# A decoder step in seven stages: where the first routed expert's weights are loaded and split, and where a stage's semaphores are cleared

## The chip, the cores and the metric

The kernel runs on one core of one Trainium2 chip. The metric is the device time of the whole program in microseconds (us), the median of some runs. A core has five engines that run side by side and meet only by semaphores: TensorE (PE in the profile; its weight loads are PEld), VectorE (DVE), ScalarE (ACT), GpSimd (POOL) and SyncE (SP, which here only issues DMAs). A "q" behind a name (POOLq, SPq) is that engine's own sequencer: branches, drains, semaphore instructions, DMA issues.

## The reference, cut to what matters

Two decoder layers over x of 4 x 512 tokens, 512 wide. Each of six sublayers is `x = x + f(layernorm(x))`. The change touches the boundaries between all of them, and above all the third, a mixture of experts over 2048 tokens:

```python
scores = sigmoid(x @ gate_w)                    # 2048 x 32
topk_w, topk_i = top_k(scores, 6)
topk_w = topk_w / (sum(topk_w) + 1e-20)
g = einsum('td,edf->tef', x, wg)                # 32 experts, 512 -> 192
u = einsum('td,edf->tef', x, wu)
routed = einsum('tef,efd,te->td', silu(g) * u, wd, combine)   # combine: topk_w at topk_i, else 0
shared = silu(x @ sg) * (x @ su) @ sd           # 512 -> 384 -> 512
x = x + routed + shared
```

The kernel computes only the chosen experts of each token.

## The kernel before

The program is seven stages, one after the other: phase_a (linear attention), phase_b (cross attention of the first layer), phase_c (gate, routing and shared experts), phase_r (routed experts), phase_d (combining of the routed rows, then attention), phase_e (cross attention), phase_f (last sublayer). Each stage is one `nc.Block()`: every engine has its own list of instructions, with its waits written out by hand; there is no planner. A Block ends with a drain on each engine and a barrier of all five. Behind it `core.end_phase()` (line 105) runs: GpSimd clears the stage's semaphores (line 107: a drain that carries the range of semaphores to be reset, then one range clear), and a second barrier of all engines follows (line 109). Only then does the next stage begin.

phase_c. SyncE loads the gate, some tables, and the weights of two shared experts one after the other into `c_up_raw` and `c_down_raw` (lines 1100 to 1107). ScalarE rounds them to the high part (`split`, line 1146), VectorE subtracts to get the low part (line 1309). All products are three matmuls: high by high, high by low, low by high. Once the slots are known, GpSimd scatters the normalized rows of each tile to `x_slots` in DRAM, 96 indirect DMAs (line 1118), and waits for all of them (line 1121). TensorE does the shared experts meanwhile.

phase_r. The slots are sorted by expert and padded to tiles of 128 rows; 127 tiles ("units") are computed always, with the expert of each read from a register (line 1587). The inputs give expert 0 three units, expert 1 four, expert 2 three. SyncE loads the rows of a unit (line 1493, ring of 4) and stores its results (line 1498). GpSimd loads raw weights of an expert by five DMAs (lines 1520 to 1524; 384, 384, 256, 128 and 128 KB, the last 64 rows of `wd` being loaded twice) into one of two raw buffers, splits them itself (lines 1537 to 1543: two casts, three subtractions) into one of four kept copies, and counts `w_done`. At the start it issues the ten DMAs of experts 0 and 1, then clears a padding (`memset` of `r_down_lo`, line 1528), which counts `padded`. TensorE waits for `padded` before its first transpose (line 1635), transposes unit 0 (line 1595), then unit 1, and then does `up` of unit 0 (lines 1598 to 1611), which waits for the split rows of unit 0 (`xt_done`) and for `w_done` of its expert. From then on each unit is: transpose of the hidden rows of the last unit, transpose of the next unit's rows, `up`, `down` of the last unit. ScalarE takes out the transposes (line 1554) and does the silu, VectorE the low parts (line 1659), the gating and the results.

phase_d. GpSimd gathers the six expert rows of each token (96 indirect DMAs, line 1784), does a small reciprocal root for each tile (`root`), and four for the next stage (`next_root`, lines 1795 to 1800), of which the last two wait for the end of the stage.

Of the kernel before, what the change touches and what calls it, by code (L numbers as in the profile page):

```python
# [16 lines left out]
F32 = mybir.dt.float32  # L17
# [63 lines left out]
class Core:  # L81


    def __init__(self, nc, ctx):
        self.nc, self.ctx, self.inner, self.sems = nc, ctx, ctx, []
# [19 lines left out]
    def end_phase(self):  # L105

        self.nc.clear_and_free_semaphores(self.sems)
        self.sems = []
        self.nc.all_engine_barrier()
        self.inner = self.ctx  # L110

# [19 lines left out]
def phase_a(core, routing, x, ctx_in, ident, wq, wk, wv, wo, rms_w, cos_t, sin_t, qdec_t, kdec_t, dmask_t, rc_t, own_t):  # L131
# [4 lines left out]
    with inner:  # L136
# [104 lines left out]
        with nc.Block() as block:  # L241
# [141 lines left out]
            def _(pool):  # L383
# [62 lines left out]
                for t in range(NT):  # L446
# [11 lines left out]
                    for i in chunks_at(t):  # L458
                        pool.wait_ge(magic_done, i + 1)
                        nc.gpsimd.tensor_tensor(c_rows[:, i % 4], c_rows[:, i % 4], c_magic[:, i % 2], ALU.add).then_inc(c_added, 1)  # L460
                        pool.wait_ge(c_added, i + 1)
                        nc.gpsimd.tensor_tensor(c_rows[:, i % 4], c_rows[:, i % 4], c_magic[:, i % 2], ALU.subtract).then_inc(c_rounded, 1)

# [275 lines left out]
def phase_b(core, routing):  # L739
# [4 lines left out]
    with inner:  # L744
# [40 lines left out]
        with nc.Block() as block:  # L785
# [8 lines left out]
            def _(pool):  # L794
# [6 lines left out]
                for p in range(PAIRS):  # L801
# [3 lines left out]
                    nc.gpsimd.tensor_tensor(pair_rows(p), pair_rows(p), magic[:, p % 2], ALU.subtract).then_inc(rounded, 1)  # L805

# [208 lines left out]

def clear_slots(sp, routing, cleared):
# [11 lines left out]
def phase_c(core, routing, gate_w, wg, wu, wd, tabs):  # L1028
# [3 lines left out]
    with inner:  # L1032
# [34 lines left out]
        up_raw = sb("c_up_raw", [P, EC, 2 * F])  # L1067
        down_raw = sb("c_down_raw", [FR, FC, E])
# [25 lines left out]
        with nc.Block() as block:  # L1094
            @block.sync
            def _(sp):
# [11 lines left out]
                sp.wait_ge(down_loaded, 16 * SHARED)  # L1108

            @block.gpsimd  # L1110
            def _(pool):
# [319 lines left out]
def phase_r(core, routing, wg, wu, wd):  # L1431
# [3 lines left out]
    with inner:  # L1435
# [9 lines left out]
        up_raw = sb("r_up_raw", [P, RAW, EC, 2 * F])  # L1445
        down_raw = sb("r_down_raw", [P, RAW, 2, E])
# [18 lines left out]
        padded = sem("r_padded")  # L1465
# [20 lines left out]
        with nc.Block() as block:  # L1486
            @block.sync
            def _(sp):
# [17 lines left out]
                for at in range(3):  # L1506
                    load_rows(Unit(at))
# [7 lines left out]
            def _(pool):  # L1515
                def load(x):
                    r = x % RAW
                    if x >= RAW:
                        pool.wait_ge(w_done, x - RAW + 1)
                    pool.dma_start(up_raw[:, r, :, 0:F], chunked(wg[x])).then_inc(w_loaded[r], 16)  # L1520
                    pool.dma_start(up_raw[:, r, :, F:2 * F], chunked(wu[x])).then_inc(w_loaded[r], 16)
                    pool.dma_start(down_raw[:, r, 0], wd[x, 0:P]).then_inc(w_loaded[r], 16)
                    for half in range(2):
                        pool.dma_start(down_raw[F1 * half:F1 * (half + 1), r, 1], wd[x, P:F]).then_inc(w_loaded[r], 16)

                for x in range(RAW):
                    load(x)
                nc.gpsimd.memset(down_lo[F1:P, :, 1].bitcast(F32), 0.0).then_inc(padded, 1)  # L1528
                pool.wait_ge(padded, 1)
                for x in range(NX):  # L1530
# [5 lines left out]
                    pool.wait_ge(w_loaded[r], 80 * (x // RAW + 1))  # L1536
                    nc.gpsimd.tensor_copy(up_hi[:, k], up_raw[:, r]).then_inc(w_hi_done, 1)
                    nc.gpsimd.tensor_copy(down_hi[:, k], down_raw[:, r]).then_inc(w_hi_done, 1)
                    pool.wait_ge(w_hi_done, 2 * x + 1)
                    nc.gpsimd.tensor_tensor(up_lo[:, k], up_raw[:, r], up_hi[:, k].bitcast(F32), ALU.subtract)  # L1540
                    pool.wait_ge(w_hi_done, 2 * x + 2)
                    nc.gpsimd.tensor_tensor(down_lo[:, k, 0], down_raw[:, r, 0], down_hi[:, k, 0].bitcast(F32), ALU.subtract)
                    nc.gpsimd.tensor_tensor(down_lo[0:F1, k, 1], down_raw[0:F1, r, 1], down_hi[0:F1, k, 1].bitcast(F32), ALU.subtract)\  # L1543
                        .then_inc(w_done, 1)
                    if x + RAW < NX:
                        load(x + RAW)

            @block.scalar
            def _(act):
# [25 lines left out]

                xt(Unit(0))
# [4 lines left out]
            def _(pe):  # L1581
# [54 lines left out]
                x_transpose(Unit(0))  # L1636
                load_expert(Unit(0))
# [18 lines left out]
            def _(dve):  # L1656
# [36 lines left out]

                xt(Unit(0))
# [17 lines left out]
def phase_d(core, routing, w_qkv, w_out):  # L1712
# [4 lines left out]
    with inner:  # L1717
# [54 lines left out]
        with nc.Block() as block:  # L1772
# [6 lines left out]
            def _(pool):  # L1779
# [26 lines left out]
                for n in range(NT):  # L1806
# [249 lines left out]
def phase_e(core, ctx_in, tabs):  # L2056
# [4 lines left out]
    with inner:  # L2061
# [113 lines left out]
        with nc.Block() as block:  # L2175
# [7 lines left out]
            def _(pool):  # L2183
# [28 lines left out]
                for u in range(UNITS + 3):  # L2212
# [5 lines left out]
                    if u >= 3 and ending(u - 3) is not None:  # L2218
                        add_rows(ending(u - 3))

# [230 lines left out]
def phase_f(core, conv_t, wq, wk, wv, wg, router_t, w_out, tabs, out):  # L2451
# [5 lines left out]
    with inner:  # L2457
# [79 lines left out]
        with nc.Block() as block:  # L2537
# [19 lines left out]
            def _(pool):  # L2557
# [40 lines left out]
                for k in range(NT + LATE):  # L2598
# [4 lines left out]
                    if k + 1 < NT:  # L2603
                        rotate(k + 1)

# [336 lines left out]
    core.end_phase()  # L2942

# [33 lines left out]
def build(nc, a, out):  # L2977
    with ExitStack() as ctx:
# [5 lines left out]
        phase_b(core, routing)  # L2984
        phase_c(core, routing, a["L0_ffn_gate_w"], a["wg_all"], a["wu_all"], a["wd_all"], a)
        phase_r(core, routing, a["wg_all"], a["wu_all"], a["wd_all"])
        phase_d(core, routing, a["qkv_t"], a["proj_t"])
# [38 lines left out]
```

## Time and profile before

| | us |
|---|---|
| median of 3 runs | 2039.81 (2038.74 to 2041.6) |
| the profiled execution, its own time | 2039.64 |
| its span, first to last instruction | 2037.7 |
| mean granted clock of TensorE, share of full | 0.919 |

The page's table of engines:

```profile
PE 1726.7 (85%) x10987; PEld 1382.1 (68%) x10988; DVE 1262.9 (62%) x2352; ACT 760.1 (37%) x1942; POOL 1060.2 (52%) x1009
```

The page then cuts the span in 40 slices of 50.9 us and gives each engine's busy tenths in each:

```profile
PE   5999994867994999999999578874999998588994
POOL 4455573413777999888930276612233330656440
PEclk9999996888996999999999789996899999699997
```

The thirteenth digit of PE, a 4, is the slice from 611 to 662 us, which has the boundary between phase_c and phase_r in it. Times in all rows are us from the start of the span; durations after "x" counts are nanoseconds where the view says so.

### The profile page before, as it was taken

The numbers are of one execution on the slowest core, as the hardware profiler recorded it, in microseconds if no ns is written. First come the engines' busy times: TensorE is split into PE (matmuls) and PEld (weight loads), VectorE is DVE, ScalarE is ACT, GpSimd is POOL, SyncE is SP. The second block draws the span as 40 slices with busy tenths as digits, with TensorE's granted clock in tenths as the row PEclk, the third lists the DMA queues.
The fourth block names the chain that finished last, engine by engine and source line by source line (L and its number), as shares of the span: only waits on it lengthen the run. The fifth ranks groups of instructions, "written<-read, shape, count | busy, mean of one in ns | idle before, by whom it ended". The sixth has DMA issues, their size and how long they took to land. (4 is left out here: it accounts for less than half of the span.)

```text
span 2037.7 us, 34076 instructions
## 1 busy us (share of the span) xinstructions
PE 1726.7 (85%) x10987; PEld 1382.1 (68%) x10988; DVE 1262.9 (62%) x2352; ACT 760.1 (37%) x1942; POOL 1060.2 (52%) x1009
## 2 busy tenths in 40 slices
PE   5999994867994999999999578874999998588994
PEld 4777783656983999999999444433667666477773
DVE  6555665876221555666666469973676776478775
ACT  3234436732111323233333234432555555434431
POOL 4455573413777999888930276612233330656440
PEclk9999996888996999999999789996899999699997
DMA  7961002012555777677744454412000000300000
GB/s 286 395 247 37 22 17 78 21 52 78 210 209 156 239 234 250 228 234 237 234 139 135 169 155 124 124 31 84 2 2 2 2 2 2 105 6 16 21 16 26
DMA packets 105794, 235.63 MB, mean 116 GB/s; under 512 B 12849, under 2 KB 17585, under 8 KB 105521
## 3 DMA queue, kind: packets, MB, share of 16 engines
q1 hardware_dynamic: 72400, 132.50, 18.8%
q0 software_dynamic: 28160, 92.30, 14.4%
q10 hardware_dynamic: 5088, 8.84, 1.2%
q8 instruction: 98, 1.61, 0.3%
q14 instruction: 48, 0.39, 0.1%
HBM read 133.46 MB, written 100.14 MB: 115 GB/s over the span
## 5 line engine op out<-in xcount | busy, mean ns | idle before, releaser
L1607 PE MATMUL bank<-r_up_hi,r_xt_hi 128*128 x508 | 182.9, 360 | 10.1 <-POOL r_down_lo L1543 10.1
L1609 PE MATMUL bank<-r_up_lo,r_xt_hi 128*128 x508 | 171.8, 338 | 0.0
L1608 PE MATMUL bank<-r_up_hi,r_xt_lo 128*128 x508 | 171.4, 337 | 0.0
L2246 ACT ACTIVATE e_prob<-bank,e_neg_top 128x128 f32<-128x128 f32 (+3 forms) x256 | 131.7, 525 | 100.6 <-DVE e_neg_top L2398 90.8
L2398 DVE TENSOR_REDUCE e_neg_top<-bank 128x2 f32<-128x256 f32 (+3 forms) x128 | 104.1, 823 | 66.7 <-PE bank L2309 64.4
L1674 DVE TENSOR_TENSOR r_ht_lo<-bank,r_ht 128x128 fp32r<-128x128 f32 x127 | 37.0, 291 | 164.7 <-ACT r_ht L1566 164.7
L1118 POOL DMA_INDIRECT x_slots<-c_xn,c_slot_i x96 | 93.8, 978 | 82.6 <-DVE c_slot_i L1364 53.7
L1784 POOL DMA_INDIRECT d_picked<-y_slots,c_slot_i x96 | 106.4, 1109 | 27.9 <-issue 27.9
L2319 PE MATMUL bank<-ident,e_prob 128*128 128x128 f32 x640 | 106.8, 288 | 12.1 <-DVEq L2420 4.5
L1566 ACT CAST r_ht<-bank 128x256 fp32r<-128x256 f32 x127 | 47.4, 373 | 181.4 <-PE bank L1617 181.4
L1540 POOL TENSOR_TENSOR r_up_lo<-r_up_raw,r_up_hi 128x1536 fp32r<-128x1536 f32 x32 | 111.8, 3493 | 0.0
L1560 ACT ACTIVATE r_act_g<-bank 128x192 f32<-128x192 f32 x127 | 42.1, 332 | 180.1 <-PE bank L1609 180.1
L1607 PEld LDWEIGHTS bank<-r_up_hi,r_xt_hi 128*128 128x128 f32 x508 | 96.6, 190 | 10.6 <-issue 10.5
L1931 PE MATMUL bank<-d_wq,d_xt 128*128 128x384 f32 x256 | 91.6, 514 | 13.5 <-ACT d_xt L1841 11.1
L1659 DVE TENSOR_TENSOR r_xt_lo<-bank,r_xt_hi 128x512 fp32r<-128x512 f32 x127 | 87.8, 691 | 23.3 <-ACT r_xt_hi L1554 19.5
L1980 DVE SCALAR_TENSOR_TENSOR x_sb<-d_picked,c_weight,x_sb 128x512 f32<-128x512 f32 x96 | 72.3, 753 | 41.5 <-DMA d_picked<-y_slots,c_slot_i 38.6
L1608 PEld LDWEIGHTS bank<-r_up_hi,r_xt_lo 128*128 128x128 f32 x508 | 96.9, 191 | 0.0
L1609 PEld LDWEIGHTS bank<-r_up_lo,r_xt_hi 128*128 128x128 f32 x508 | 96.2, 189 | 0.0
L1595 PE MATMUL bank<-ident,r_rows 128*128 128x128 f32 x508 | 77.4, 276 | 18.3 <-POOL r_down_lo L1528 18.3
L2319 PEld LDWEIGHTS bank<-ident,e_prob 128*128 128x128 f32 x640 | 69.5, 144 | 27.9 <-ACT e_prob L2246 21.4
L71 PE MATMUL bank<-f_w_hi,f_xt_hi 128*128 128x512 f32 x192 | 81.6, 425 | 7.5 <-DVE f_xt_lo L2809 7.5
L1683 DVE COPY r_y<-bank 128x512 f32<-128x512 f32 x127 | 86.4, 680 | 0.9 <-PE bank L1633 0.9
(389 smaller groups left out, 5248.6 us busy)
## 6 DMA issues: line engine op xcount, KB each, us to landing
r_rows<-x_slots SPq DMA_DIRECT2D x127, 256.0 KB, 3.3
y_slots<-r_y SPq DMA_DIRECT2D x127, 256.0 KB, 2.6
x_slots<-c_zeros SPq DMA_DIRECT2D x15, 2048.0 KB, 19.1
r_up_raw<-in_wg_all_dram POOLq DMA_DIRECT2D x32, 384.0 KB, 4.1
r_up_raw<-in_wu_all_dram POOLq DMA_DIRECT2D x32, 384.0 KB, 4.6
r_down_raw<-in_wd_all_dram POOLq DMA_DIRECT2D x32, 256.0 KB, 4.9
r_down_raw<-in_wd_all_dram POOLq DMA_DIRECT2D x64, 128.0 KB, 5.9
rounded_context<-a_w_raw ACTq DMA_DIRECT2D x16, 256.0 KB, 2.0
```

Source lines behind the costliest of these rows:

```text
L1118: nc.gpsimd.indirect_dma_start(out=routing.x_slots, out_offset=bass.IndirectOffsetOnAxis(ap=routing.slot[:, t, k:k + 1], axis=0), in_=xn[: ...
L1540: nc.gpsimd.tensor_tensor(up_lo[:, k], up_raw[:, r], up_hi[:, k].bitcast(F32), ALU.subtract)
L1607: nc.tensor.matmul(out, xt_hi[:, u.slot(2), c], hi, start=c == 0, stop=False)
L1608: nc.tensor.matmul(out, xt_lo[:, u.slot(2), c], hi, start=False, stop=False)
L1609: last = nc.tensor.matmul(out, xt_hi[:, u.slot(2), c], up_lo[:, k, c, :].rearrange("p a n -> p (a n)"), start=False, stop=c == EC - 1)
L1659: nc.vector.tensor_tensor(xt_lo[:, u.slot(2)], bank[u.slot(2)][:].rearrange("p (c n) -> p c n", c=EC), xt_hi[:, u.slot(2)].bitcast(F32), A ...
L1683: nc.vector.tensor_copy(y[:, r], bank[6 + u.slot(2)][:]).then_inc(y_done, 1)
L1784: nc.gpsimd.indirect_dma_start(out=picked[:, n % RING, k], out_offset=None, in_=routing.y_slots, in_offset=bass.IndirectOffsetOnAxis(ap=ro ...
L1931: last = nc.tensor.matmul(bank[2 + half][:, 0:HALF], xt[:, n % 2, e], wq[:, e, HALF * half:HALF * (half + 1)], start=e == 0, stop=e == EC - 1)
L2246: nc.scalar.activation(prob[:, u % 2, j, 0:cols], bank[j][:, 0:cols], ACT.Exp, bias=neg_top[:, PLACE[t] % 4, h:h + 1], accum_out=total[:, ...
L2319: last = nc.tensor.transpose(bank_of("p", u, i)[:, at:at + P], prob[:, u % 2, j, k * P:(k + 1) * P], core.ident[:])
L2398: nc.vector.tensor_reduce(neg_top[:, PLACE[t] % 4, h:h + 2], psum[:, j:j + 2, 0:cols], AX.X, ALU.max, negate=True)\
```

## The change

Semaphores: `end_phase` no longer clears nor has a barrier; it only hands the list to `clear_used`, which GpSimd's instruction list of the next stage calls: at its end in phase_b, phase_r and phase_f, behind the last scatter and ahead of the wait for it in phase_c, behind the loop over tiles and ahead of the last two `next_root` in phase_d, in the middle (unit 32 of 64) in phase_e. After phase_f the clear and one barrier stay as they were.

Weights: expert 0's raw weights are loaded by SyncE in phase_c, behind the splits of the shared experts, into buffers that outlive the stage. In phase_r ScalarE and VectorE split them first thing. SyncE loads expert 1's, between the rows of unit 0 and of unit 1. GpSimd begins with the memset and with expert 1's split; the load of expert 2 stands between its casts and its subtractions.

```diff
     def end_phase(self):
-        self.nc.clear_and_free_semaphores(self.sems)
-        self.sems = []
-        self.nc.all_engine_barrier()
+        self.used, self.sems = self.sems, []
         self.inner = self.ctx
+    def clear_used(self):
+        if self.used:
+            self.nc.clear_and_free_semaphores(self.used)
+        self.used = []
...
 # Routing
+    def reserve(self, core):
+        self.up_raw = core.sb("c_up_raw", [P, EC, 2 * F])
+        self.down_raw = core.sb("c_down_raw", [P, 2, E])
...
 # phase_c, SyncE
-                sp.wait_ge(down_loaded, 16 * SHARED)
+                sp.wait_ge(up_done, SHARED)
+                sp.dma_start(up_raw[:, :, 0:F], chunked(wg[0])).then_inc(up_loaded, 16)
+                sp.dma_start(up_raw[:, :, F:2 * F], chunked(wu[0])).then_inc(up_loaded, 16)
+                sp.wait_ge(down_done, SHARED)
+                sp.dma_start(routing.down_raw[:, 0], wd[0, 0:P]).then_inc(down_loaded, 16)
+                for half in range(2):
+                    sp.dma_start(routing.down_raw[(F - P) * half:(F - P) * (half + 1), 1], wd[0, P:F]).then_inc(down_loaded, 16)
+                sp.wait_ge(up_loaded, 32 * (SHARED + 1))
+                sp.wait_ge(down_loaded, 16 * (SHARED + 3))
...
 # phase_c, GpSimd
+                core.clear_used()
                 pool.wait_ge(scattered, 16 * NT * TOPK)
...
 # phase_r; load(queue, x, loaded) is the five DMAs of before, on the queue it is given
 # SyncE
-                for at in range(3):
+                load_rows(Unit(0))
+                load(sp, 1, second_loaded)
+                for at in range(1, 3):
                     load_rows(Unit(at))
 # GpSimd
-                for x in range(RAW):
-                    load(x)
                 nc.gpsimd.memset(down_lo[F1:P, :, 1].bitcast(F32), 0.0).then_inc(padded, 1)
                 pool.wait_ge(padded, 1)
-                for x in range(NX):
+                for x in range(1, NX):
...
+                    if x == 1:
+                        pool.wait_ge(second_loaded, 80)
+                    else:
+                        pool.wait_ge(w_loaded[r], 80 * (x // RAW))
                     (the two casts)
+                    if x == 1:
+                        load_next(RAW)          # waits for first_split, then load(pool, 2, ...)
                     (the three subtractions)
                     if x + RAW < NX:
-                        load(x + RAW)
+                        load_next(x + RAW)      # waits for w_done of the expert before, as load did
+                core.clear_used()
 # ScalarE, ahead of xt(Unit(0))
+                nc.scalar.copy(up_hi[:, 0], routing.up_raw[:]).then_inc(first_hi, 1)
+                nc.scalar.copy(down_hi[:, 0], routing.down_raw[:]).then_inc(first_hi, 1)
 # TensorE, behind x_transpose(Unit(0))
+                pe.wait_ge(first_split, 1)
+                pe.sem_inc(w_done, 1)
 # VectorE, ahead of xt(Unit(0))
+                dve.wait_ge(first_hi, 1)
+                nc.vector.tensor_tensor(up_lo[:, 0], routing.up_raw[:], up_hi[:, 0].bitcast(F32), ALU.subtract)
+                dve.wait_ge(first_hi, 2)
+                nc.vector.tensor_tensor(down_lo[:, 0, 0], routing.down_raw[:, 0], down_hi[:, 0, 0].bitcast(F32), ALU.subtract)
+                nc.vector.tensor_tensor(down_lo[0:F1, 0, 1], routing.down_raw[0:F1, 1], down_hi[0:F1, 0, 1].bitcast(F32), ALU.subtract)\
+                    .then_inc(first_split, 1)
...
 # phase_d, GpSimd
+                core.clear_used()
                 next_root(2)
                 next_root(3)
 # phase_e, GpSimd, in the loop over u
+                    if u == UNITS // 2:
+                        core.clear_used()
...
 # behind phase_f
     core.end_phase()
+    core.clear_used()
+    nc.all_engine_barrier()
```

## Rows read from the trace of the kernel before

**Rows 1.** Windows, phase_r: start:end, length, busy per engine, PEclk, DMA share, GB/s.

```profile
620.80:1150.40 529.60, 504.78 (x2921) 460.63 (x2921) 299.83 (x762) 151.80 (x381) 370.95 (x321) 0.97 0.65 206
```

**Rows 2.** Waits, 600 to 660 us: total us, times, longest.

```profile
PE bank L1607 <- POOL r_down_lo L1543: 10.1, 1, 10.1
```

**Rows 3.** Timeline, start of phase_r: start, us, engine, line, what [idle before].

```profile
620.82 11.18 SPq L1493 DMA_DIRECT2D r_rows<-x_slots  x6
...
627.82 1.80 POOL L1528 MEMSET r_down_lo<- 64x2048 f32 x1
629.67 1.97 PE L1595 MATMUL bank<-ident,r_rows 128*128 128x128 f32 x8 [18.25 <-POOL r_down_lo L1528]
...
633.27 1.46 POOL L1537 CAST r_up_hi<-r_up_raw 128x1536 fp32r<-128x1536 f32 x1 [3.65 <-DMA r_down_raw<-in_wd_all_dram]
...
640.28 1.25 POOL L1543 TENSOR_TENSOR r_down_lo<-r_down_raw,r_down_hi 64x512 fp32r<-64x512 f32 x1
641.74 0.68 PE L1607 MATMUL bank<-r_up_hi,r_xt_hi 128*128 x1 [10.10 <-POOL r_down_lo L1543]
```

**Rows 4.** Timeline, PE and POOL: `up` of units 2 and 3, expert 1's last subtraction.

```profile
652.98 0.42 PE L1607 MATMUL bank<-r_up_hi,r_xt_hi 128*128 x1
656.87 0.42 PE L1607 MATMUL bank<-r_up_hi,r_xt_hi 128*128 x1
...
652.04 1.29 POOL L1543 TENSOR_TENSOR r_down_lo<-r_down_raw,r_down_hi 64x512 fp32r<-64x512 f32 x1
```

**Rows 5.** Timeline, phase_c: the splits of the second shared expert.

```profile
449.78 1.48 ACT L1148 CAST c_up_hi<-c_up_raw 128x1536 fp32r<-128x1536 f32 x1 [1.20 <-DMA c_up_raw<-in_wu_all_dram]
451.17 1.04 ACT L1150 CAST c_down_hi<-c_down_raw 96x1024 fp32r<-96x1024 f32 x1
454.08 1.74 DVE L1311 TENSOR_TENSOR c_up_lo<-c_up_raw,c_up_hi 128x1536 fp32r<-128x1536 f32 x1
455.74 1.21 DVE L1313 TENSOR_TENSOR c_down_lo<-c_down_raw,c_down_hi 96x1024 fp32r<-96x1024 f32 x1
```

**Rows 6.** SyncE's issues (timeline); landings (DMA view, line of `r_rows`): us from issue.

```profile
444.85 0.37 SPq L1103 DMA_DIRECT2D c_up_raw<-in_wg_all_dram  x1
445.98 0.33 SPq L1107 DMA_DIRECT2D c_down_raw<-in_wd_all_dram  x1
...
c_down_raw<-in_wd_all_dram SPq DMA_DIRECT2D x1, 384.0 KB, 5.0
...
d_wq<-in_qkv_t_dram SPq DMA_DIRECT2D x1, 1536.0 KB, 8.2
d_wo<-in_proj_t_dram SPq DMA_DIRECT2D x1, 1024.0 KB, 14.0
...
DMA to landing us min/median/max: 3.0/3.0/3.0
```

**Rows 7.** Sequencer instructions by line: count, ns min/median/max, first and last start.

```profile
L1094 POOLq DRAIN  x1: 7892/7892/7892, 612.0 to 612.0; - x1
L1094 SPq EVENT_SEMAPHORE  x1: 17/17/17, 620.1 to 620.1; - x1
...
L1772 POOLq DRAIN  x1: 7901/7901/7901, 1395.2 to 1395.2; - x1
...
L107 POOLq DRAIN  x7: 93/103/162, 325.3 to 2037.0; - x7
```

**Rows 8.** Waits of SyncE's sequencer, whole span: us, times, longest.

```profile
SPq L109 <- PEq L109: 4.1, 7, 0.8
```

**Rows 9.** Timeline of POOL: the last scatter of phase_c; the last gather, phase_d's end.

```profile
609.08 0.96 POOL L1118 DMA_INDIRECT x_slots<-c_xn,c_slot_i  x1 [0.30 <-issue]
...
1330.09 1.27 POOL L1784 DMA_INDIRECT d_picked<-y_slots,c_slot_i  x1 [0.30 <-issue]
...
1393.71 0.20 POOL L1798 TENSOR_SCALAR x_rstd<-d_e_var 128x4 f32<-128x4 f32 x1 [36.07 <-ACT d_square L1870]
```

**Rows 10.** Windows with the granted clock (behind POOL's column): phase_c's and phase_r's rise.

```profile
444.00:446.00 2.00, 2.00 (x7) 1.58 (x6) 2.00 (x3) 0.00 (x0) 0.00 (x0) 0.60 0.08 6
...
650.00:651.00 1.00, 1.00 (x6) 1.00 (x6) 0.07 (x1) 0.00 (x0) 1.00 (x2) 0.79 0.12 43
```

More of the change, by code:

```diff
@@ L84, in __init__ @@
     def __init__(self, nc, ctx):
-        self.nc, self.ctx, self.inner, self.sems = nc, ctx, ctx, []
+        self.nc, self.ctx, self.inner, self.sems, self.used = nc, ctx, ctx, [], []
         self.psum = ctx.enter_context(nc.psum_tensor("bank", [P, 8, 512], F32))
@@ L1066, in phase_c @@
         first_f = sb("c_first_f", [1, NX])
-        up_raw = sb("c_up_raw", [P, EC, 2 * F])
-        down_raw = sb("c_down_raw", [FR, FC, E])
+        up_raw, down_raw = routing.up_raw, routing.down_raw[0:FR]
         up_hi = sb("c_up_hi", [P, SHARED, EC, 2 * F], F32R)
@@ L1444, in phase_r @@
         xt_lo = sb("r_xt_lo", [P, 2, EC, P], F32R)
-        up_raw = sb("r_up_raw", [P, RAW, EC, 2 * F])
-        down_raw = sb("r_down_raw", [P, RAW, 2, E])
+        up_raw = [routing.up_raw, sb("r_up_raw", [P, EC, 2 * F])]
+        down_raw = [routing.down_raw, sb("r_down_raw", [P, 2, E])]
         up_hi = sb("r_up_hi", [P, KEPT, EC, 2 * F], F32R)
@@ L1464, in phase_r, with load @@
         y_ps, y_done, kept_free = sem("r_y_ps"), sem("r_y_done"), sem("r_kept_free")
-        padded = sem("r_padded")
+        padded, first_hi, first_split, second_loaded = sem("r_padded"), sem("r_first_hi"), sem("r_first_split"), sem("r_second_loaded")
+        def load(queue, x, loaded):
+            r = x % RAW
+            queue.dma_start(up_raw[r][:, :, 0:F], chunked(wg[x])).then_inc(loaded, 16)
+            queue.dma_start(up_raw[r][:, :, F:2 * F], chunked(wu[x])).then_inc(loaded, 16)
+            queue.dma_start(down_raw[r][:, 0], wd[x, 0:P]).then_inc(loaded, 16)
+            for half in range(2):
+                queue.dma_start(down_raw[r][F1 * half:F1 * (half + 1), 1], wd[x, P:F]).then_inc(loaded, 16)
         def run(eng, step):
@@ L1515, in _, with load_next @@
             def _(pool):
-                def load(x):
-                    r = x % RAW
-                    if x >= RAW:
+                def load_next(x):
+                    if x == RAW:
+                        pool.wait_ge(first_split, 1)
+                    else:
                         pool.wait_ge(w_done, x - RAW + 1)
[L1520 to L1524, printed above, removed]
-                for x in range(RAW):
-                    load(x)
+                    load(pool, x, w_loaded[x % RAW])
                 nc.gpsimd.memset(down_lo[F1:P, :, 1].bitcast(F32), 0.0).then_inc(padded, 1)
                 pool.wait_ge(padded, 1)
-                for x in range(NX):
+                for x in range(1, NX):
                     r, k = x % RAW, x % KEPT
@@ L1535, in _ @@
                         pool.sem_inc(kept_free, 1)
[L1536 to L1543, printed above, removed]
+                    if x == 1:
+                        pool.wait_ge(second_loaded, 80)
+                    else:
+                        pool.wait_ge(w_loaded[r], 80 * (x // RAW))
+                    nc.gpsimd.tensor_copy(up_hi[:, k], up_raw[r][:]).then_inc(w_hi_done, 1)
+                    nc.gpsimd.tensor_copy(down_hi[:, k], down_raw[r][:]).then_inc(w_hi_done, 1)
+                    if x == 1:
+                        load_next(RAW)
+                    pool.wait_ge(w_hi_done, 2 * x - 1)
+                    nc.gpsimd.tensor_tensor(up_lo[:, k], up_raw[r][:], up_hi[:, k].bitcast(F32), ALU.subtract)
+                    pool.wait_ge(w_hi_done, 2 * x)
+                    nc.gpsimd.tensor_tensor(down_lo[:, k, 0], down_raw[r][:, 0], down_hi[:, k, 0].bitcast(F32), ALU.subtract)
+                    nc.gpsimd.tensor_tensor(down_lo[0:F1, k, 1], down_raw[r][0:F1, 1], down_hi[0:F1, k, 1].bitcast(F32), ALU.subtract)\
                         .then_inc(w_done, 1)
                     if x + RAW < NX:
-                        load(x + RAW)
+                        load_next(x + RAW)
+                core.clear_used()
             @block.scalar
@@ L2219, in _ @@
                         add_rows(ending(u - 3))
+                    if u == UNITS // 2:
+                        core.clear_used()
             @block.scalar
@@ L2604, in _ @@
                         rotate(k + 1)
+                core.clear_used()
             @block.scalar
@@ L2942, in phase_f @@
     core.end_phase()
+    core.clear_used()
+    nc.all_engine_barrier()
 def constants():
@@ L2984, in build @@
         phase_b(core, routing)
+        core.inner = early = ExitStack()
+        routing.reserve(core)
         phase_c(core, routing, a["L0_ffn_gate_w"], a["wg_all"], a["wu_all"], a["wd_all"], a)
         phase_r(core, routing, a["wg_all"], a["wu_all"], a["wd_all"])
+        early.close()
         phase_d(core, routing, a["qkv_t"], a["proj_t"])
```

## The prediction, made before the changed kernel ran

> **What bounds the kernel now.** I read the page's slices first, for where TensorE falls off; then the windows by stage; then the waits and the timeline around the dip; then the sequencers' own instructions at the boundaries. In phase_r TensorE is busy 504.78 of 529.60 us [rows 1]. So a gain inside the stage can come only from the 24.8 us in which it is not, and most of them lie at the start: the waits show TensorE's first `up` 10.1 us behind GpSimd's last subtraction for expert 0 [rows 2], and the timeline shows the rest [rows 3]. SyncE issues the first rows at 620.82. GpSimd has ten load instructions ahead of the memset at 627.82, and TensorE's first transposes, at 629.67, had waited for that memset. Expert 0's weights are there at 633.27, the split runs to 641.53, and the first `up` starts at 641.74. The other stages' first steps are not touched, but all have the boundary: SyncE's sequencer waited 4.1 us in seven barriers of line 109, 0.8 at most [rows 8]. The boundary of phase_c ends 8 us late for another reason, a GpSimd drain of 7.9 us, and so does that of phase_d [rows 7]; both are priced below.
>
> The profiled execution took 2039.64 us with a span of 2037.7; the median of the runs is 0.17 above it. All terms are differences within this execution.
>
> **Boundaries: semaphores cleared later, one barrier less.** Removed between two stages are GpSimd's reset drain and range clear and the second barrier. For phase_c to phase_r the Block's barrier lets SyncE go at 620.1 [rows 7] and it issues its first DMA of the next stage at 620.82 [rows 3]: 0.7 us. For the seven, SyncE's waits alone are 4.1 us; the last, after phase_f, stays as it is, about 0.6, and each has some 0.05 to 0.1 us of drain and release beside the wait. So six boundaries are worth 3.5 + 6 x 0.07 = 3.9 us, of which 0.7 belong to the start of phase_r and are counted there: 3.2 us for the other five. Every stage starts with its own first loads or small operations and none of them was prepared during the clear, so all of the 3.2 reaches the end.
>
> The clears come back on GpSimd, at 0.1 us a drain and a clear of the same order [rows 7]. In phase_b, phase_r and phase_f they stand behind its last work. In phase_c they stand behind the last scatter (609.08 + 0.96) and before a wait which holds until about 611.8 anyway, as the Block's drain begins at 612.0. In phase_d, what is queued behind is the root that then sat 36.07 us waiting for ScalarE [rows 9]. In phase_e they are within GpSimd's slack; if that cover failed, each costs 0.3 to 0.5 us. I take 0.
>
> **Start of phase_r.** I take 620.15 as the release.
>
> Memset: first on GpSimd now, 620.2 to 622.0 (1.80, rows 3). It no longer holds TensorE.
>
> Expert 0's split, at the durations of the same sizes in phase_c [rows 5]: ScalarE 1.48 + 1.04, so high parts at 621.7 and 622.7; VectorE 1.74 from 621.7 to 623.4, then the down part, 1.21 as one instruction, now two, so 1.3 to 1.4: `first_split` at 624.8. Its weights landed in phase_c: 1280 KB issued near 456, where [rows 5] the shared splits end, 150 us ahead of the stage's end; hidden.
>
> Rows of unit 0: 620.2 + 3.0 as the landing beside it says [rows 6] = 623.2; four transposes take half of the 1.97 us of eight [rows 3], so 624.2; ScalarE 0.6 and VectorE 0.7 more, behind their split work: `xt_done` at 625.5.
>
> Rows of unit 1: the new order puts expert 1's five DMAs between the rows of unit 0 and of unit 1 on SyncE's queue, and TensorE transposes unit 1 before `up` of unit 0. In the trace before, a row load issued beside GpSimd's weight loads landed in 3.0 us [rows 6]; but those weights were on the other queue. Two big loads on SyncE's queue, issued back to back, landed one behind the other: `d_wq` after 8.2 us and `d_wo` after 14.0 [rows 6]. I take the rows as queued. A shared expert of three times 384 KB on SyncE took from 444.85 to 445.98 + 5.0 = 450.98, 6.1 us [rows 6]. Expert 1 has 128 KB more, and the rows ahead of it and behind it 256 KB each; taking some 2 us of the 6.1 as start and landing, 1152 KB flow in 4 us, so these 640 KB add 0.4 + 0.8 + 0.8 us. Unit 1's rows land at 620.2 + 6.1 + 2.0 = 628.3, its transposes end at 629.3, and `up` of unit 0 starts there. Everything else is ready by 625.5. Against 641.74 that is 12.4 us.
>
> The Trainium skill, "DMA: Bandwidth & Descriptors", section on queues, rings and completion order, says that each DMA engine takes turns between queue rows but consumes the descriptors of one row in ring order. By that rule the 3.0 us landing holds only for loads on different rows and the start is 629.3; without it, 625.5. No row here has a small load behind a big one on SyncE's queue.
>
> Bounds of this term: at the one end unit 1's rows land as fast as before (3.0 us), and `xt_done` of unit 0 sets the start, 625.5, a gain of 16.2. At the other end all 1792 KB come at the pace of `d_wq`, 1536 KB in 8.2 us with gathers beside it [rows 6]: 9.6 us, so 629.8 and a start at 630.8, a gain of 10.9. I take 12.4, as its row is nearest in size and queue.
>
> **Is something else late then?** Expert 1. Its weights land at about 627.5 (620.2 + 0.8 + 6.1 + 0.4). GpSimd's split of one expert took 633.27 to 641.53, 8.3 us, and between casts and subtractions stand now five load instructions: ten took 620.8 to 627.8 [rows 3], so 3.5 us. It is ready at 639.3. Unit 3 is the first that needs it: in the trace its `up` came 656.87 - 641.74 = 15.1 us after that of unit 0 [rows 3, 4], so at 644.4. Slack 5.1 us (before: 653.33 against 656.87, 3.5), and with three or four units of 3.9 us [rows 4] for each expert, GpSimd's split and loads, 11.8 us, keep up. The rows of unit 2 land with 1 us more.
>
> The clock: TensorE ran its first units at 1.2 GHz until about 650.4 [rows 10], and will again, since it idles from 611 on. `up` of unit 0 to that of unit 2 took 11.24 us where full speed gives 2 x 3.89 = 7.8 [rows 3, 4], so 8.7 us at the low level cost 3.5, 0.4 us lost for each. In phase_c the rise came only between 444 and 446 [rows 10], some 11 us after the first matmuls. I take the same price as before, with 1.5 us to either side.
>
> **The sum.** 12.4 + 3.2 = 15.6 us; 2039.64 - 15.6 = 2024.0 us, and by the median 2024.2. Its own range is 2019.5 (start at 625.5, clock 0.7 us better) to 2027.1 (start at 630.8, clock 1.5 worse).
>
> **Rivals.**
>
> 1. The late drain goes away too. GpSimd's Block drain took 7.892 us in phase_c and 7.901 in phase_d, the two stages with 96 indirect DMAs, in phase_d 64 us after the last gather; a drain right behind it takes 0.1 [rows 7, 9]. If it is bookkeeping that the first drain after such DMAs pays, then the reset drain, now ahead of it, pays it under the 36.07 us wait of phase_d, and from 610.04 on in phase_c. Then phase_d ends 7.8 us earlier and phase_c, 610.04 + 7.9 + 0.4 against 619.9, 1.6 us: 9.4 more, 2014.7 us. For it: one drain after another is cheap. Against: line 107's drain is of its own form, with a range to reset, and has stood only behind a Block's drain, so its 0.1 us says nothing of what it does there.
>
> 2. Unit 1's rows are not held up, or TensorE is not held by them: 625.5, 3.8 us more, 2020.3 us. For it the 3.0 us row, against it `d_wq` and `d_wo`.
>
> 3. The start is gained only in part: unit 1's rows or expert 1 come much later. Expert 1 costs something only if it lands after 632.6; at 633.3, where expert 0 landed before, it costs 0.7. With both and a late clock, gains of 4 to 11 us: 2029 to 2036. Should the first weights not have been the bound at all, only the boundaries' 3.9 would be left, 2035.7; the 10.10 us idle with its releaser [rows 3] speaks against that.
>
> 4. Slower: the clock. TensorE's work at the start is now cut into pieces: four transposes at 623, four at 628, then `up`. If the grant did not rise where it did, each us at 1.2 GHz loses 0.4. To lose the whole 15.6 it would have to stay low 39 us longer than before; 60 us longer gives 2048. For it: the rise in phase_c needed 11 us though TensorE was busy. Against: from `up` of unit 0 on the work is the same as before.
>
> **How the numbers follow.** Forecast 0.60; rival 1 0.20; rival 2 0.08; rival 3 0.08; rival 4, and any new stall of its size, 0.04. The point is the forecast's, 2024.1, between its two readings. The range takes in rival 1 with a us to spare, 2013, and ends at 2028.5; outside are most of rival 3 and rival 4. Changes under 0.2%, 4 us, are about what a measurement here can't tell from none: faster by more 0.93, within 0.03, slower 0.04.
>
> **What would show it.** Right: no instruction of line 109's kind between stages, each first DMA 0.1 us behind the Block's release; the first `up` 9.1 us behind the release of phase_c, with unit 1's transposes right ahead of it and a wait for `r_rows` ahead of those; no wait of `up` of unit 3 for GpSimd; phase_r some 11.7 us shorter from its first instruction; drains of 7.9 us in the Blocks of phase_c and phase_d. Wrong: those drains short (rival 1), `up` at 5.4 us behind the release (2), TensorE idle before unit 3 (3), a granted clock of 0.5 beyond 645 (4).

## The result: 2007.3 us, 32 us less than before

The changed kernel takes 2007.32 us (median of 4 runs, 2003.15 to 2008.37) against 2039.73 us of the kernel before beside it (2038.74 to 2041.6): a ratio of 0.9836, with a 95% interval of 0.9819 to 0.9853. The forecast was 2024.1 with a range of 2013.0 to 2028.5. The direction was right, the size half of what came: 32.4 us, not 15.6.

The page of the changed kernel, its engines and the slices of TensorE:

```profile
PE 1727.1 (86%) x10987; PEld 1382.7 (69%) x10988; DVE 1266.2 (63%) x2355; ACT 762.6 (38%) x1944; POOL 1046.7 (52%) x994
...
PE   5989995776997999999999578876999998688994
```

The instructions of TensorE are the same, and its busy time too; what went is idle time. The best first cut is the time between the moments at which the Block's barrier lets SyncE go, stage by stage (read from each Block's `EVENT_SEMAPHORE` of SPq, as the row of line 1094 in [rows 7]). All profiles stand in the table; the second number is how long TensorE's clock was at its low level in the stage.

```
us (of them at 1.2 GHz)   a            b            c            r            d            e            f
before                    325.2 (31)   102.9 (41)   192.0 (45)   529.7 (31)   253.5 (66)   328.9 (42)   304.7 (72)
before_again              325.8 (31)   102.5 (38)   191.9 (41)   529.0 (31)   254.1 (73)   328.9 (42)   304.8 (72)
after                     327.8 (31)   102.2 (41)   181.7 (31)   514.8 (10)   246.8 (65)   329.6 (50)   302.1 (70)
after_again               326.1 (27)   102.1 (41)   181.3 (31)   514.6 (13)   246.2 (59)   326.6 (39)   302.6 (70)
w_only                    328.5 (34)   103.0 (41)   192.1 (45)   515.3 (14)   254.2 (73)   327.8 (41)   302.5 (70)
s_only                    327.9 (34)   102.4 (41)   181.7 (31)   529.5 (28)   245.9 (65)   329.6 (46)   302.0 (70)
s_early                   325.8 (34)   100.8 (38)   190.1 (37)   526.9 (25)   252.2 (68)   329.7 (46)   302.0 (70)
s_half                    325.7 (34)   100.8 (38)   187.1 (34)   526.1 (24)   247.7 (67)   327.5 (41)   302.2 (70)
b_reset                   328.2 (31)   102.4 (38)   182.0 (34)   528.9 (28)   245.9 (55)   330.2 (44)   304.5 (72)
b_plain                   331.0 (41)   103.1 (41)   188.1 (34)   526.6 (25)   246.0 (58)   330.1 (44)   304.6 (72)
rows_first                323.6 (27)   102.2 (41)   181.6 (31)   514.7 (7)    245.8 (61)   329.7 (46)   303.0 (71)
rows_first_late2          327.1 (34)   100.7 (38)   182.3 (31)   511.9 (13)   246.5 (63)   330.7 (50)   304.8 (73)
```

Three stages carry the change: phase_r 14.9 us, phase_c 10.3, phase_d 6.7. The first is what the forecast spoke of. The other two, 17.0 us together, are more than four times what it gave all six boundaries, 3.9.

**The start of phase_r after.** The timeline, columns as in [rows 3], which it answers; ahead of it SyncE's release and TensorE's waits from 600 to 660 us:

```profile
L1105 SPq EVENT_SEMAPHORE  x1: 17/17/17, 611.7 to 611.7; - x1
...
PE bank L1628 <- DMA r_rows<-x_slots: 8.9, 2, 4.8
...
611.80 0.35 SPq L1521 DMA_DIRECT2D r_rows<-x_slots  x1
611.80 1.80 POOL L1553 MEMSET r_down_lo<- 64x2048 f32 x1 [2.25 <-POOLq L1105]
611.82 1.47 ACT L1607 CAST r_up_hi<-c_up_raw 128x1536 fp32r<-128x1536 f32 x1 [4.90 <-PEq L1105]
...
613.32 1.76 DVE L1730 TENSOR_TENSOR r_up_lo<-c_up_raw,r_up_hi 128x1536 fp32r<-128x1536 f32 x1 [2.04 <-ACT r_up_hi L1607]
...
614.62 0.70 PE L1628 MATMUL bank<-ident,r_rows 128*128 128x128 f32 x4 [4.06 <-DMA r_rows<-x_slots]
...
615.60 0.68 DVE L1733 TENSOR_TENSOR r_down_lo<-c_down_raw,r_down_hi 64x512 fp32r<-64x512 f32 x1
616.20 0.68 DVE L1694 TENSOR_TENSOR r_xt_lo<-bank,r_xt_hi 128x512 fp32r<-128x512 f32 x1
619.78 1.46 POOL L1565 CAST r_up_hi<-r_up_raw 128x1536 fp32r<-128x1536 f32 x1 [6.18 <-DMA r_down_raw<-in_wd_all_dram]
620.16 1.12 PE L1628 MATMUL bank<-ident,r_rows 128*128 128x128 f32 x4 [4.84 <-DMA r_rows<-x_slots]
620.93 0.67 PE L1640 MATMUL bank<-r_up_hi,r_xt_hi 128*128 x1
```

Expert 0's split is over at 616.3, unit 0 is ready at 616.9, and TensorE, done with unit 0's transposes at 615.3, stands still for 4.84 us, until unit 1's rows have landed behind expert 1's weights. The first `up` starts 9.2 us behind the release; before it was 641.74 - 620.1 = 21.6. This wait, a DMA's, took the place of the one that was removed, as foreseen.

**The drains after.** GpSimd's sequencer, columns as in [rows 7]: the Block's drains of phase_c and phase_d, and the reset drains (line 113) that now stand ahead of them; with them the last scatter and the first instructions of phase_e:

```profile
L1105 POOLq DRAIN  x1: 54/54/54, 611.5 to 611.5; - x1
L1813 POOLq DRAIN  x1: 48/48/48, 1373.1 to 1373.1; - x1
...
L113 POOLq DRAIN  x1: 15259/15259/15259, 594.4 to 594.4; - x1
L113 POOLq EVENT_SEMAPHORE_RANGE_CLEAR  x1: 174/174/174, 609.7 to 609.7; - x1
...
L113 POOLq DRAIN  x2: 92/396/699, 1325.0 to 1325.8; - x2
...
608.60 0.96 POOL L1137 DMA_INDIRECT x_slots<-c_xn,c_slot_i  x1 [0.30 <-issue]
...
1371.85 1.02 POOL L1841 TENSOR_TENSOR x_rstd<-x_rstd,neg_half 128x4 f32<-128x4 f32 x1
1373.43 4.18 POOL L2229 TENSOR_SCALAR e_xn<-x_sb,x_moments,x_rstd 128x512 f32<-128x512 f32 x2 [0.56 <-POOLq L1813]
```

The drains of 7.892 and 7.901 us are gone: 0.054 and 0.048. And they did not move. The reset drain of phase_c was issued at 594.4, while scatters were still queued, and ended at 594.4 + 15.26 = 609.66, 0.1 us behind the last scatter; that of phase_d took 0.7 us, the length of the small operation in front of it (it is two drains, 0.70 and 0.09, as two ranges are cleared). In this kernel no instruction shows the 7.9 us any more. From the end of the last scatter to the release of phase_c it takes 2.2 us, where it took 10.0.

### The profile page after: what moved, and what is told of

Same layout as the page of the kernel before. It is cut to its first block and busy times, and to the rows that moved or that the text cites. A ratio compares the mean times of both kernels' runs of the same rounds, so it can differ in the third digit from the quotient of the medians.

```text
span 2005.8 us, 34014 instructions
## 1 busy us (share of the span) xinstructions
PE 1727.1 (86%) x10987; PEld 1382.7 (69%) x10988; DVE 1266.2 (63%) x2355; ACT 762.6 (38%) x1944; POOL 1046.7 (52%) x994
## 5 line engine op out<-in xcount | busy, mean ns | idle before, releaser
L71 PE MATMUL bank<-a_w_hi,a_xt_hi 128*128 128x512 f32 x192 | 84.7, 441 | 3.8 <-DVE a_w_lo L615 2.3
L1973 PEld LDWEIGHTS bank<-d_wq,d_xt 128*128 128x128 f32 x256 | 50.7, 202 | 51.3 <-ACT d_xt L1883 13.2
```

What stands on the lines that cost most here:

```text
L71: nc.tensor.matmul(out, a_hi, b_hi, start=start, stop=False)
L1973: last = nc.tensor.matmul(bank[2 + half][:, 0:HALF], xt[:, n % 2, e], wq[:, e, HALF * half:HALF * (half + 1)], start=e == 0, stop=e == EC - 1)
```

## The experiments

Each is a kernel of its own, timed beside the kernel before in one of three series, in which before took 2040.13 us (s_only, w_only, b_reset, b_plain), 2040.06 (s_early, s_half, rows_first, after_again) and 2039.64 (rows_first_late2, before_again). Three of them have a single execution each, and no interval.

**s_only and w_only: the two parts alone.** s_only is the kernel before with `end_phase`, `clear_used` and its calls as in the change, and nothing else. w_only has the rest, with this in place of it:

```diff
     def end_phase(self):
-        self.used, self.sems = self.sems, []
+        self.nc.clear_and_free_semaphores(self.sems)
+        self.sems = []
+        self.nc.all_engine_barrier()
         self.inner = self.ctx
```

> The kernel before with the semaphore part of the change alone; the weights of expert 0 as before. Theory D (a reset drain of GpSimd, standing behind the indirect DMAs and ahead of the Block's drain, makes that drain short, and costs nothing of its own): phase_c and phase_d lose about 8 us each and the six barriers 3.9, so 19 to 20 us less than before, about 2020. Rival theory W (the surplus over my forecast comes from the weights part, or from a start of phase_r that runs better than priced): only the boundaries' 3.9 us, about 2036. In the start of phase_r the first up stays 21 us behind the Block's release, less 0.7.

> The kernel before with the weights part alone; semaphores cleared at the end of each stage with the second barrier, as before. Theory D: phase_r 14 us shorter (first up 12.4 us earlier, the clock's rise 1 to 2 us earlier), GpSimd's drains in phase_c and phase_d still 7.9 us, 2025.5. Rival theory W: 25 us or more less than before, about 2013, with the drains short.

s_only: 2020.01 us, ratio 0.9917 (0.9893 to 0.9942). w_only: 2023.80 us, 0.9929 (0.9908 to 0.9951). By the medians 20.1 and 16.3 us; they add up to 36, the change as a whole gives 32.4 and, in after_again, 37.7. The drains of phase_c and phase_d, first in s_only, then in w_only:

```profile
L1099 POOLq DRAIN  x1: 54/54/54, 611.7 to 611.7; - x1
L1779 POOLq DRAIN  x1: 54/54/54, 1387.1 to 1387.1; - x1
```

```profile
L1099 POOLq DRAIN  x1: 7892/7892/7892, 615.5 to 615.5; - x1
L1805 POOLq DRAIN  x1: 7901/7901/7901, 1385.0 to 1385.0; - x1
```

The weights part alone gains what the forecast gave the whole change, and its drains are as before. The surplus is in the semaphore part.

**b_reset: the kernel before and two clears of a semaphore that nobody uses.** No barrier is removed and no real semaphore is treated otherwise.

```diff
+                nc.clear_and_free_semaphores([nc.alloc_semaphore(name="spare0")])
                 pool.wait_ge(scattered, 16 * NT * TOPK)
...
+                nc.clear_and_free_semaphores([nc.alloc_semaphore(name="spare1")])
                 next_root(2)
```

> The kernel before with one thing added: in phase_c (behind the last scatter, ahead of the wait for it) and in phase_d (behind the loop, ahead of the last two next_root) GpSimd clears one spare, unused semaphore, which puts a reset drain and a range clear there. Theory D: the Block's drains of phase_c and phase_d fall from 7.9 us to under 0.1, the program is 15.8 to 16.5 us shorter, about 2023.6. Rival (the range of the stage's real semaphores matters, or the missing barrier): drains stay 7.9 us and the time stays at 2039.8.

2023.91 us, ratio 0.9936 (0.9914 to 0.9958): two lines that compute nothing give 16.2 us. The rows, each stage's added drain and then its Block's:

```profile
L1121 POOLq DRAIN  x1: 15262/15262/15262, 595.3 to 595.3; - x1
L1094 POOLq DRAIN  x1: 49/49/49, 612.4 to 612.4; - x1
...
L1813 POOLq DRAIN  x1: 690/690/690, 1340.4 to 1340.4; - x1
L1773 POOLq DRAIN  x1: 54/54/54, 1387.2 to 1387.2; - x1
```

So neither the missing barrier nor the real semaphores matter for the drains. A reset drain with its range clear, between the indirect DMAs and the Block's drain, is enough, even when the range is one unused semaphore. The two always come as a pair here, so which of them does it is not shown.

**b_plain: the same two places, a plain drain.** `nc.gpsimd.drain()` in place of the clears.

> The kernel before with a plain drain of GpSimd, without a range to reset, at the same two places. Theory D1 (any first drain behind such DMAs pays some 7.9 us, and the next is free): phase_d hides it, 7.8 us less; in phase_c the drain runs beside or behind the last scatters and 0 to 8 us are gained: 2024 to 2032. Theory D2 (only the reset form is free of it): in phase_d the first plain drain takes 7.9 us under the wait and the Block's is short (the same 7.8 us), or, if each plain drain pays anew, nothing is gained and phase_c loses up to 8: 2040 to 2048. What tells D1 from D2 is the plain drain's own length in both stages, near 7.9 us or near zero.

2031.88 us, ratio 0.9959 (0.9944 to 0.9975): 8.3 us, half of b_reset.

```profile
L1121 POOLq DRAIN  x1: 23060/23060/23060, 598.7 to 598.7; - x1
L1094 POOLq DRAIN  x1: 49/49/49, 621.9 to 621.9; - x1
...
L1813 POOLq DRAIN  x1: 8538/8538/8538, 1348.2 to 1348.2; - x1
```

In phase_c it ended at 621.76, 7.9 us behind the last scatter (612.9 + 0.96), and the Block's drain was short: the price was paid in the same place, on the path. From the last scatter's end to the release it is 8.3 us, against 10.0 in before and 2.2 in b_reset. In phase_d it took 8.5 us, 0.6 of them the operation ahead of it, under the long wait, and the stage is 246.0 us long, as with the reset. The two forms differ: the plain drain pays for the DMAs in front of it and can only be hidden; the reset drain, with its range clear, cancels the price.

**s_early: the clears of phase_c and phase_d ahead of the indirect DMAs** (one execution). s_only with `core.clear_used()` as the first line of GpSimd's list in both stages.

> As s_only (semaphore part alone), but the clears of phase_c and phase_d stand at the start of GpSimd's list, ahead of all its indirect DMAs. Theory D (what matters is that the reset drain stands behind the DMAs and ahead of the Block's drain): the Block's drains of phase_c and phase_d are 7.9 us again, and only the boundaries' 3.9 us are left of the semaphore part, about 2036. Rival (the missing clear and barrier at the stage's end shortens the drain, wherever the clear went): both drains under 0.1 us, about 2020.

```profile
L1099 POOLq DRAIN  x1: 7897/7897/7897, 608.7 to 608.7; - x1
L1779 POOLq DRAIN  x1: 7901/7901/7901, 1387.8 to 1387.8; - x1
```

The drains are back. The time was 2030.03 us, 6 less than expected, and its stages b, c, r, d and f are each 1.7 to 2.8 us shorter than in before_again, where the boundary explains 0.5 to 0.9. It also had 10 us less of low clock in all. In phase_r part of it can be seen: from the `up` of unit 0 to that of unit 3 it took 13.0 us, against 15.4 in before_again, with the clock's rise 3.1 us behind the first `up` and not 9.4. The drains decide the question; the 6 us are not explained in full.

**s_half: the clears in the middle of the DMAs** (one execution). In phase_c behind 48 of the 96, in phase_d behind 72 of the 96.

> As s_only, but with the clear of phase_c behind 48 of its 96 scatters and that of phase_d behind 72 of its 96 gathers. If the drain costs a fixed amount for each indirect DMA since the last reset drain (7.9 us / 96 = 82 ns), the Block's drains are 48 x 0.082 = 3.9 us in phase_c and 24 x 0.082 = 2.0 us in phase_d. If it is one fixed price as soon as there is any such DMA, 7.9 us in both.

```profile
L1099 POOLq DRAIN  x1: 3982/3982/3982, 609.4 to 609.4; - x1
L1780 POOLq DRAIN  x1: 2027/2027/2027, 1385.3 to 1385.3; - x1
```

3.98 us for 48 and 2.03 for 24, 83 and 84 ns each, against 82 for 96. The differences between the three give 81.5 ns a DMA both times, (7.892 - 3.982) / 48 and (3.982 - 2.027) / 24, over a fixed 0.07 us. So the price of a plain drain is proportional to the indirect DMAs that GpSimd has issued since the last drain, long after they have landed. The time was 2019.58 us, 20.5 less than before beside it, where the shorter drains explain 9.8 and the boundaries were given 3.9; as in s_early some 7 us are left, of which the clock's earlier rise in phase_r is a part (12.9 us from `up` to `up`).

Ordinary loads have such a price too, hidden here. GpSimd's Block drain of phase_r and the operation that ends last ahead of it, in before (160 loads from GpSimd since its last drain) and in w_only (150 loads), then the drain alone in after (150 loads, with a reset drain behind them):

```profile
1037.52 1.28 POOL L1543 TENSOR_TENSOR r_down_lo<-r_down_raw,r_down_hi 64x512 fp32r<-64x512 f32 x1
L1486 POOLq DRAIN  x1: 10073/10073/10073, 1032.9 to 1032.9; - x1
...
1026.27 1.27 POOL L1566 TENSOR_TENSOR r_down_lo<-r_down_raw,r_down_hi 64x512 fp32r<-64x512 f32 x1
L1507 POOLq DRAIN  x1: 9268/9268/9268, 1021.6 to 1021.6; - x1
...
L1514 POOLq DRAIN  x1: 59/59/59, 1016.0 to 1016.0; - x1
```

The drain ends 4.2 us behind that operation in before and 3.4 in w_only. That is less for each DMA than the 82 ns, and not in proportion to the loads; why is open. It costs nothing, as the stage goes on for 107 us more.

**rows_first and rows_first_late2: what holds the first `up` now.** rows_first has one swap in SyncE's list; rows_first_late2 has also GpSimd's `load_next(RAW)` behind the subtractions of expert 1, where it stood between casts and subtractions.

```diff
                 load_rows(Unit(0))
+                load_rows(Unit(1))
                 load(sp, 1, second_loaded)
-                for at in range(1, 3):
-                    load_rows(Unit(at))
+                load_rows(Unit(2))
```

> The changed kernel with one swap: SyncE loads the rows of unit 1 ahead of expert 1's weights. Theory Q (the rows wait behind the weights in SyncE's queue and hold the first up): unit 1's transposes start about 3 us behind those of unit 0, the first up about 5 us behind the Block's release of phase_c in place of 9.2; expert 1 is ready 0.8 us later, about 20.5 us behind the release, while unit 3 asks for it 13.5 us behind the first up, so 1 to 2 us of the 4 come back as a wait there: phase_r 2 to 3.5 us shorter. Rival (the landing of unit 1's rows has nothing to do with the order): first up at 9.2 us behind the release as before.

rows_first: 2005.30 us, 0.9834 (0.9806 to 0.9862). The `up` of unit 0 and of unit 3 and the rows of expert 1's split, with SyncE's release at 607.4:

```profile
613.77 0.67 PE L1640 MATMUL bank<-r_up_hi,r_xt_hi 128*128 x1
...
617.78 1.46 POOL L1565 CAST r_up_hi<-r_up_raw 128x1536 fp32r<-128x1536 f32 x1 [8.50 <-DMA r_down_raw<-in_wd_all_dram]
...
629.60 0.44 PE L1640 MATMUL bank<-r_up_hi,r_xt_hi 128*128 x1 [2.29 <-POOL r_down_lo L1573]
```

The first `up` came 6.4 us behind the release, 2.8 earlier than in after, so the order in the queue was what held it. But expert 1's weights are now read by GpSimd 10.4 us behind the release, not 8.1, 2.3 us later where 0.8 was expected, and unit 3 waits 2.29 us for them. The stage is 514.7 us long, as in after: it did not get the 2 to 3.5 us shorter that were expected, as the gain turned into a new wait.

> rows_first with one more edit: GpSimd issues the load of expert 2 behind expert 1's last subtraction, not between its casts and its subtractions. In rows_first the first up came 2.9 us earlier (6.3 behind the release, not 9.2), but phase_r was as long as before (514.7 against 514.8); expert 1 was ready only 22.0 us behind the release, where unit 3 could have asked for it at about 19.6. If that wait gave the gain back: expert 1 is ready at 18.7, no wait at unit 3, phase_r about 512 us and 2 to 3 us less than after_again, near 2000. Rival (the gain was given back by the clock's rise or by something later in the stage): phase_r stays at 514.7.

rows_first_late2: phase_r 511.9 us, 2.7 less than after_again; its first `up` is 6.4 us behind the release, as in rows_first, and expert 1 is ready at 18.8. TensorE's waits from 604 to 700 us:

```profile
PE bank L1628 <- DMA r_rows<-x_slots: 5.2, 1, 5.2
PE bank L1628 <- issue: 1.7, 1, 1.7
...
PE bank L1650 <- DVE r_hid L1701: 0.8, 1, 0.8
```

The wait for GpSimd is gone and the gain is there, in the stage. The total is 2002.78 us, ratio 0.9821 (0.9797 to 0.9844), against 2002.41 of after_again, measured at another time: a gain of 2.7 us is below what the totals can tell here, and that either order beats the changed kernel as a whole isn't shown.

**after_again and before_again: how far do stages differ that no edit touches?** before_again is one execution.

> The changed kernel once more, beside the others on the same chip, to see how far stages that the change does not touch differ from run to run: phase_a and phase_f, which differed by +2.6 and -2.6 us between the two profiles, differ by as much again; phase_c 181.7, phase_r 514.8, phase_d 246 us within 1 us each.

> The kernel before once more, with a profile, for the stages that no edit touches: if the differences in phase_a and phase_f between the profiles are of the run and not of the change, phase_a lies anywhere from 323 to 331 us and phase_f from 302 to 305; phase_c 190 to 192, phase_d 252 to 254, with drains of 7.89 and 7.90 us again.

after_again: 2002.41 us, ratio 0.9819 (0.9790 to 0.9847). before_again: 2039.68 us. phase_c, phase_r and phase_d repeat within 0.7 us in both. Between after and after_again phase_a and phase_f differ by 1.7 and 0.5 us, less than expected, and phase_e by 3.0; as a whole the changed kernel came out at 2007.32 once and at 2002.41 once. phase_a runs from 323.6 to 331.0 over the twelve profiles. The ends go with the time at the low clock (27 us of it at 323.6, 41 at 331.0), but that is not all: with 31 us of it phase_a is anywhere from 325.2 to 328.2. phase_f is 302.0 to 303.0 with 70 or 71 us and 304.5 to 304.8 with 72 or 73.

## Why the prediction was wrong, point by point

**Which step failed.** Not a mis-sized term of the forecast's sum, but the choice between it and rival 1. The working said, of the clears, "they stand behind the last scatter ... I take 0", and gave 0.20 to the chance that they also take away the late drain. They did: 7.892 to 0.054 us and 7.901 to 0.048 (s_only and b_reset show the cause). The rival's condition was read well (96 indirect DMAs in both stages, still 7.9 us when the last had landed 64 us ago, a second drain is cheap) and its price in phase_d was right: 7.8 against 7.85 in the drain. The argument that won against it, that the reset drain had stood only behind a Block's drain and so its 0.1 us says nothing, was sound as an argument for not knowing; it was no ground for 0.60 against 0.20. Even the rival underpriced phase_c: it had the 7.9 us paid from the last scatter on, which leaves 1.6 us to gain, and b_plain shows about this for a plain drain: 8.3 us from the last scatter to the release, 1.7 less than before. With the reset form the 7.9 us vanish. The range's low end, 2013.0, was set to take in this rival at 2014.7, so the same 6.3 us are what it lacked. The rival less these 6.3 us is 2008.4, near the median of 2007.32; that it is so near is partly luck, as the same kernel took 2002.41 in after_again.

**Boundaries, 3.9 us: not contradicted, not isolated.** s_only has 20.1 us, of which the two drains are 15.7; 4.4 are left. s_early, with the drains back, was 10.0 us faster in its one execution, so the size is not fixed. By stage the clock's steps are mostly larger than the boundary: between before and after, phase_b has -0.7, phase_e +0.7 and phase_f -2.6. Only phase_b allows a comparison at like clock: with 41 us of it low it takes 102.9 to 103.1 with the second barrier and 102.1 to 102.4 without, with 38 us 102.4 to 102.5 and 100.7 to 100.8. What the trace shows directly is that no second barrier is left between stages, and that SyncE's first DMA comes 0.1 us behind the Block's release (611.7 and 611.80), where it came 0.7 behind [rows 3, 7].

**The start of phase_r, 12.4 us: right, and for its reason.** Measured 21.6 - 9.2 = 12.4; in the second pair, before_again and after_again, 20.9 and 8.9, so about 12. Step by step, behind the release: expert 0's split foreseen at 4.65, was 4.6; unit 0 ready 5.35, was 5.2; unit 1's rows landed 8.1, were there at 8.4 (their transposes began at 620.16); first `up` 9.15, was 9.2. That the rows queue behind the weights decided between 9.15 and 5.35, and rows_first confirmed it with 2.8 us. The Trainium skill's rule of ring order within one queue row ("DMA: Bandwidth & Descriptors", section on queues, rings and completion order) had said the same, and the trace agrees: a row load behind the five weight DMAs landed in 5.2 us, the one ahead of them in 2.7. One row was misread at the outset: the 10.1 us of [rows 2] are how long TensorE's first `up` had waited for GpSimd's last subtraction, and not how far behind it the `up` came, which is 0.2 us (641.53 and 641.74). No term rests on it.

**Expert 1: right in sign, its slack smaller.** Ready 19.1 us behind the release by the working, 631.42 - 611.7 = 19.7 in the trace. Unit 3 asked for it at 634.40, not 5.1 but 3.0 us later, since the clock rose sooner and expert 1 was 0.6 us later than foreseen. rows_first then fell into just this gap.

**The clock, 0 with 1.5 us to either side: 1.6 between the two profiles, and not shown to be of the change.** In after the rise came near 625.3, 4.4 us behind the first `up`, not 8.7. The row of one microsecond around it, and the `up` of unit 3, which [rows 4, 10] have for before:

```profile
625.00:626.00 1.00, 0.19 (x2) 0.07 (x2) 0.48 (x2) 0.33 (x1) 0.98 (x2) 0.86 1.08 379
...
634.40 0.42 PE L1640 MATMUL bank<-r_up_hi,r_xt_hi 128*128 x1
```

From the first `up` to that of unit 3 it is 13.5 us, where it was 15.1. But kernels with the old start of phase_r show both: 15.1 to 15.4 in before, before_again, s_only and b_reset, 12.9 to 13.1 in s_early, s_half and b_plain. So the 1.6 us may be luck. With the 12.4 they make 14.0 of phase_r's 14.9. Most of the last 0.9 lies behind unit 3 (492.9 us from its `up` to the release in before, 492.1 in after), where the clock was high in both but for the last us of before; its cause is open.

phase_c gained 7.8 us behind its last scatter, the drain, and 2.5 ahead of its first one, which comes 56.6 us behind the release where it came 59.2. The low clock goes with that in part: ahead of the first scatter it was low for 30.7 us in before, before_again and w_only (59.1 to 59.2), for 27.3 in b_reset (56.8) and in s_early, s_half and rows_first_late2 (57.4), for 23.9 in b_plain (56.9) and in after, after_again, s_only and rows_first (56.3 to 56.7). As b_reset and b_plain have the second barrier and are as quick as those without it, the barrier is not what gave the 2.5 us. Why the clock rose sooner in some kernels is open.

**The sum, afterwards.** Drains 15.7, boundaries 3.9, start of phase_r 11.7 (12.4 less its boundary), clock in phase_r 1.6: 32.9, against 32.4 measured there and 37.7 in after_again. That it comes so near the first is partly luck: phase_a's +2.6, phase_f's -2.6 and phase_c's 2.5 ahead of the scatters are in none of the terms.

## What to carry to other kernels

Read the drains at a stage's end as you read any instruction: a GpSimd drain that takes microseconds while its engine is idle may be a price for DMAs issued by GpSimd, and one line hides it under a wait (a plain drain) or cancels it (the clear of a range of semaphores). The wait for the DMAs' own semaphore stayed in its place in all of these kernels. When a rival rests on something that no trace has shown, "it has never been seen there" speaks as little against it as for it. And where two loads in one queue both gate the start, swapping them only moves the wait unless the chain behind the later one gets shorter too.

## What the runs showed of the hardware that was not expected

- A plain drain on GpSimd costs 81.5 ns, over a fixed 0.07 us, for each indirect DMA that it has issued since its last drain: 7.89 us for 96, 3.98 for 48, 2.03 for 24, also long after they have landed. Behind 160 and 150 ordinary loads from GpSimd it was 4.2 and 3.4 us. A drain that carries a range of semaphores to reset took none of this (0.7 us in phase_d, with an operation of 0.57 us in front of it), and the plain drain behind it and its range clear took 0.05 us, even where the range was one unused semaphore.
- Where the drain stands in the list says little of its start and length in a trace: the sequencer issued phase_c's at 594.4, twelve scatters ahead of its place, and it ran beside them to 609.66.
- Stages that no edit touches differ by up to 7 us between profiles (phase_a 323.6 to 331.0), only in part with the time that the clock spends at 1.2 GHz.
